# Block-two tile ahead of the last P x V, one bank list, other closing order, last tile in four pieces

### What is the reference?

```python
x = _layernorm(x + _L0_attn_ref(x, wq, wk, wv, wo))
x = _layernorm(x + _L0_ffn_ref(x, W, b, A, B, gate_w, gate_b))

def _L0_attn_ref(x, wq, wk, wv, wo):          # 32 query heads, 8 KV heads, window 1024
    q, k, v = rope(x @ wq), rope(x @ wk), x @ wv
    allowed = (j <= i) & (j > i - 1024)
    attn = softmax(where(allowed, q @ k.T * 128 ** -0.5, neg))
    return (attn @ v) @ wo

def _L0_ffn_ref(x, W, b, A, B, gate_w, gate_b):
    r = RANKS[argmax(x @ gate_w.T + gate_b)]   # top-1 of (8, 16, 32, 64), routing weight 1
    return x @ W.T + b + (x @ A[:r].T) @ B[:, :r].T
```

### What does the change do?

The 64 tiles of the product with wo follow one list of (block, token tile, bank), `WOSEQ`. 28 of the 32 matmuls of tile 3 of block 1 stand between the block-0 work and the last P x V, in bank 5, with block 1's weights waited for chunk by chunk; block 0's tile 5 comes after that tile is finished. Each tile waits for the last earlier user of its own bank. The second layer's first tiles wait for the users of their banks only, not for all 64. Closings 5 and 6 of block 0 stand after the first tile of block 1, closing 7 with those of the first two tiles after the second. SyncE issues the first `um` transpose ahead of the last `z1` transpose. The last token tile's scaling and stores are in four quarters, two of the stores issued by ScalarE.

```diff
-WO0_ORDER = (3, 4, 5, 0, 1, 2, 6, 7)
+def _wo_seq():
+    head = [(0, 3, 3), (0, 4, 4), (0, 0, 0), (0, 1, 1), (0, 2, 2), (0, 6, 6), (0, 7, 7), (1, 3, 5),
+            (0, 5, 3), (1, 4, 4), (1, 0, 0), (1, 1, 1), (1, 2, 2), (1, 5, 6), (1, 6, 7), (1, 7, 5)]
+    for i in range(16, 64):
+        head.append((i // 8, i % 8, head[i - 8][2]))
+    return head
+
+
+WOSEQ = _wo_seq()
+
+
+def wo_bank_free(i):
+    return max([j + 1 for j in range(i) if WOSEQ[j][2] == WOSEQ[i][2]], default=0)
+
+
+def wo_last_use(bk):
+    return 1 + max(i for i in range(64) if WOSEQ[i][2] == bk)
...
-            wo_mm(0, 7, 14, 28).then_inc(s_wf, 3)
+            wo_mm(0, 7, 7, 14, 28).then_inc(s_wf, 3)
+            t.wait_ge(s_exp, NU)
+            wo_mm(1, 3, 5, 0, 28)
             av(127)
-            t.wait_ge(s_exp, NU)
-            for tt in WO0_ORDER:
-                if tt == 3:
-                    t.wait_ge(s_dcp, NP - 2)
-                if tt == 6:
+            for i, (ob, tt, bk) in enumerate(WOSEQ):
+                if i == 0:
                     t.wait_ge(s_dcp, NP - 1)
-                if tt == 2:
+                if i == 4:
                     t.wait_ge(s_dcp, NP)
-                wo_mm(0, tt, 28, 32, first=0 if tt > 5 else 28).then_inc(s_wj, 1)
-            for c in range(4):
-                t.wait_ge(s_w1x[c], 16)
-            for ob in range(1, 8):
-                for tt in range(8):
-                    if ob == 1:
-                        t.wait_ge(s_wev, WO0_ORDER.index(tt) + 1)
-                    else:
-                        t.wait_ge(s_wev, (ob - 1) * 8 + tt + 1)
-                    if tt == 0 and ob > 1:
-                        for c in range(4):
-                            t.wait_ge(s_w[blk_of(ob)][c], 16 * wcount(ob))
-                    wo_mm(ob, tt, 0, 32).then_inc(s_wj, 1)
+                if wo_bank_free(i):
+                    t.wait_ge(s_wev, wo_bank_free(i))
+                if ob > 1 and tt == 0:
+                    for c in range(4):
+                        t.wait_ge(s_w[blk_of(ob)][c], 16 * wcount(ob))
+                if i == 7:
+                    mm = wo_mm(1, 3, 5, 28, 32)
+                elif ob == 0:
+                    mm = wo_mm(0, tt, bk, 28, 32, first=0 if tt > 5 else 28)
+                else:
+                    mm = wo_mm(ob, tt, bk, 0, 32)
+                mm.then_inc(s_wj, 1)
...
-            t.wait_ge(s_wev, 64)
...
                     if ob == 0:
+                        t.wait_ge(s_wev, max(wo_last_use(bk) for bk in ((m % 6,) + ((6 + tt,) if tt < 2 else ())))
+                                  if tt < 6 else 64)
...
-                        if ob == 1 and tt == 0:
-                            for t0 in range(8 - CLOSELAG, 8):
-                                ffn_close(0, t0)
-                        ffn_close(ob, tt)
+                        if m == 8:
+                            ffn_close(0, 5)
+                            ffn_close(0, 6)
+                        elif m == 9:
+                            ffn_close(0, 7)
+                            ffn_close(1, 0)
+                            ffn_close(1, 1)
+                        else:
+                            ffn_close(ob, tt)
...
+                if tt == 7:
+                    for i in range(2):
+                        a.activation(stg(tt, 1024 * i, 1024), zt(tt, 1024 * i, 1024), AF.Identity,
+                                     bias=nbias[:, tt:tt + 1], scale=rstd[:, tt:tt + 1]).then_inc(s_oa, 1)
+                        a.wait_ge(s_oa, 8 + i)
+                        a.dma_start(out=y[896:1024, 1024 * i:1024 * i + 1024],
+                                    in_=stg(tt, 1024 * i, 1024)).then_inc(s_y7, 16)
+                    continue
...
-            for tt in range(8):
+            for tt in range(7):
+                z1_transpose(tt)
+            um_transpose(0)
+            z1_transpose(7)
+            for tt in range(1, 8):
+                um_transpose(tt)
...
+                if tt == 7:
+                    for i in range(2):
+                        s.wait_ge(s_ov, 8 + i)
+                        s.dma_start(out=yr[:, 2048 + 1024 * i:3072 + 1024 * i],
+                                    in_=stg(tt, 2048 + 1024 * i, 1024)).then_inc(s_y[1], 16)
+                    continue
```

More of the change, by code:

```diff
@@ L280, in build_program @@
         s_oa, s_ov = sem("out_scalar"), sem("out_vector")
-        s_y = (sem("y_out0"), sem("y_out1"))
+        s_y, s_y7 = (sem("y_out0"), sem("y_out1")), sem("y_out_last")
         def tensor_program(t):
@@ L433, in tensor_program, with wo_mm @@
                     wo_partial(wo_upto(u), wo_upto(u + 1))
-            def wo_mm(ob, tt, k0, k1, first=0, last=31):
+            def wo_mm(ob, tt, bk, k0, k1, first=0, last=31):
                 for kc in range(k0, k1):
-                    mm = t.matmul(bank(tt), dview[:, kc, tt * 128:(tt + 1) * 128],
+                    if ob == 1 and tt == 3 and kc % 8 == 0:
+                        t.wait_ge(s_w1x[kc // 8], 16)
+                    mm = t.matmul(bank(bk), dview[:, kc, tt * 128:(tt + 1) * 128],
                                   wchunk(ob, kc), start=(kc == first), stop=(kc == last))
@@ L443, in tensor_program @@
             t.wait_ge(s_spd, 5)
-            wo_mm(0, 6, 0, 28)
+            wo_mm(0, 6, 6, 0, 28)
             av(125)
             t.wait_ge(s_spd, 6)
-            wo_mm(0, 7, 0, 14)
+            wo_mm(0, 7, 7, 0, 14)
             av(126)
-            wo_mm(0, 7, 14, 28).then_inc(s_wf, 3)
+            wo_mm(0, 7, 7, 14, 28).then_inc(s_wf, 3)
+            t.wait_ge(s_exp, NU)
+            wo_mm(1, 3, 5, 0, 28)
             av(127)
-            t.wait_ge(s_exp, NU)
-            for tt in WO0_ORDER:
-                if tt == 3:
-                    t.wait_ge(s_dcp, NP - 2)
-                if tt == 6:
+            for i, (ob, tt, bk) in enumerate(WOSEQ):
+                if i == 0:
                     t.wait_ge(s_dcp, NP - 1)
-                if tt == 2:
+                if i == 4:
                     t.wait_ge(s_dcp, NP)
-                wo_mm(0, tt, 28, 32, first=0 if tt > 5 else 28).then_inc(s_wj, 1)
-            for c in range(4):
-                t.wait_ge(s_w1x[c], 16)
-            for ob in range(1, 8):
-                for tt in range(8):
-                    if ob == 1:
-                        t.wait_ge(s_wev, WO0_ORDER.index(tt) + 1)
-                    else:
-                        t.wait_ge(s_wev, (ob - 1) * 8 + tt + 1)
-                    if tt == 0 and ob > 1:
-                        for c in range(4):
-                            t.wait_ge(s_w[blk_of(ob)][c], 16 * wcount(ob))
-                    wo_mm(ob, tt, 0, 32).then_inc(s_wj, 1)
+                if wo_bank_free(i):
[10 more added lines that the diff above has]
+                mm.then_inc(s_wj, 1)
             def ffn_close(ob, tt):
@@ L692, in ln_head @@
                 v.wait_ge(s_lnv, 4 * k + 4)
-            for o in range(64):
-                ob, tt = divmod(o, 8)
+            part_adds = 0
+            for o, (ob, tt, bk) in enumerate(WOSEQ):
                 v.wait_ge(s_wj, o + 1)
-                if ob == 0:
-                    tt = WO0_ORDER[tt]
-                bk = tt
                 z = zt(tt, ob * 512, 512)
@@ L704, in vector_program @@
                     v.tensor_add(part(tt), bank(bk), part(tt)).then_inc(s_wa, 1)
-                    v.wait_ge(s_wa, o + 1)
+                    part_adds += 1
+                    v.wait_ge(s_wa, part_adds)
                     v.tensor_add(z, part(tt), z).then_inc(s_wev, 1)
@@ L754, in vector_program @@
                         v.wait_ge(s_y[tt % 2], 32 * (tt // 2))
-                    v.tensor_scalar(stg(tt, 2048, 2048), zt(tt, 2048, 2048), rstd[:, tt:tt + 1],
-                                    nbias[:, tt:tt + 1], ALU.mult, ALU.add).then_inc(s_ov, 1)
+                    np_ = 2 if tt == 7 else 1
+                    w = 2048 // np_
+                    for i in range(np_):
+                        v.tensor_scalar(stg(tt, 2048 + w * i, w), zt(tt, 2048 + w * i, w), rstd[:, tt:tt + 1],
+                                        nbias[:, tt:tt + 1], ALU.mult, ALU.add).then_inc(s_ov, 1)
         def gpsimd_program(g_):
@@ L802, in ob_chunk_used @@
                 elif o < 8:
-                    g_.wait_ge(s_wj, 8 * (o + 1))
+                    g_.wait_ge(s_wj, 9 if o == 0 else 8 * (o + 1))
                 else:
@@ L855, in gpsimd_program @@
                 chunk_load(0, c, wo_r[3])
-            g_.wait_ge(s_wev, 8)
+            g_.wait_ge(s_wev, 9)
             res_load(2)
@@ L891, in sync_program, with z1_transpose @@
                                       in_=pbuf(u)).then_inc(s_pt[p % NPT][u % 2], 16)
-            for tt in range(8):
+            def z1_transpose(tt):
                 s.wait_ge(s_z1, tt + 1)
@@ L895, in sync_program, with um_transpose @@
                                       in_=zt(tt)).then_inc(s_zt[tt], 16)
-            for tt in range(8):
+            def um_transpose(tt):
```

(3 more changed lines are left out.)

### What did one profiled run look like?

The page is one execution under the profiler, slowest core; times in us unless marked ns, Lnnn a source line. Parts: engine busy times, 40 slices in busy tenths (PEclk is TensorE's granted clock), DMA queues, the critical chain, the costliest instruction groups (busy, mean ns, idle before and its releaser), DMA issues.

```text
span 2135.8 us, 31087 instructions; the slowest of 8 cores (2110.5 to 2135.8 us)
## 1 busy us (share of the span) xinstructions
PE 2064.9 (97%) x10688; PEld 1007.6 (47%) x10688; DVE 997.5 (47%) x2418; ACT 587.2 (27%) x1000; POOL 117.7 (6%) x177
## 2 busy tenths in 40 slices
PE   6999999999999999999997989999999999999997
PEld 2444444555555555555553444444444444444443
DVE  0040027888888878787878732211225121111124
ACT  0050035555555656555555400000000000000003
POOL 4000000000000000000000010000000000000000
PEclk9999999999999999999999999999999999999999
DMA  9993958888878888888887999356649544444417
GB/s 151 169 171 57 165 106 139 139 134 142 145 142 138 134 147 143 148 134 140 140 148 124 171 126 163 54 94 94 93 73 188 100 81 79 79 79 79 68 32 295
DMA packets 398746, 267.19 MB, mean 125 GB/s; under 512 B 349568, under 2 KB 357888, under 8 KB 396544
## 3 DMA queue, kind: packets, MB, share of 16 engines
q0 software_dynamic: 49744, 162.11, 46.4%
q1 hardware_dynamic: 348848, 103.10, 26.8%
HBM read 324.24 MB, written 16.78 MB: 160 GB/s over the span
## 4 chain that ended last, share of the span: by engine, by line
PE 85%; DMA 6%; SPq 3%; DVE 3%; issue 2%; ACT 1%; POOL 0%; DVEq 0%; ACTq 0%; POOLq 0%
PE PS L356 25%; PE PS L494 19%; PE PS L437 18%; PE PS L287 6%; PE PS L411 5%; PE PS L338 5%; DMA R<-R 4%; PE PS L390 2%; DMA R<-wquad 2%; SPq L894 2%; PE PS L391 2%; SPq L890 1%; DVE PS L630 1%; ACT R L567 1%; PE PS L476 1%
## 5 line engine op out<-in xcount | busy, mean ns | idle before, releaser
L356 PE MATMUL PS<-XB,R 128*128 128x512 bf16 x2816 | 665.4, 379 | 0.7 <-ACT R L538 0.7
L494 PE MATMUL PS<-R,KV 128*128 128x512 bf16 x2048 | 463.4, 381 | 1.5 <-DVE XB L708 1.5
L356 PEld LDWEIGHTS PS<-XB,R 128*128 128x128 bf16 x2816 | 265.7, 98 | 254.3 <-issue 2.0
L567 ACT ACTIVATE R<-PS,nmax 128x1152 bf16<-128x1152 f32 x256 | 312.0, 1219 | 243.1 <-DVE rcp L643 194.8
L437 PE MATMUL PS<-R,KV 128*128 128x512 bf16 x1624 | 352.3, 380 | 0.0
L494 PEld LDWEIGHTS PS<-R,KV 128*128 128x128 bf16 x2048 | 201.3, 98 | 246.3 <-issue 7.5
L437 PEld LDWEIGHTS PS<-R,KV 128*128 128x128 bf16 x1624 | 159.3, 98 | 192.1 <-issue 1.8
L635 DVE TENSOR_SCALAR_CACHE_REDUCE PS<-PS,nmid 128x256 f32<-128x256 f32 (+6 forms) x224 | 199.9, 892 | 43.1 <-DVE PS L630 43.1
L287 PE MATMUL PS<-XB,R 128*128 128x512 bf16 x768 | 170.3, 384 | 21.3 <-DMA R<-wquad 21.3
L739 DVE TENSOR_TENSOR XB<-PS,XB 128x512 bf16<-128x512 f32 x64 | 44.2, 690 | 295.6 <-PE PS L476 295.6
L708 DVE TENSOR_TENSOR XB<-PS,XB 128x512 bf16<-128x512 f32 x58 | 40.1, 691 | 276.0 <-PE PS L437 276.0
(11 more groups left out here) (78 smaller groups left out, 1369.5 us busy)
## 6 DMA issues: line engine op xcount, KB each, us to landing
R<-wsl POOLq DMA_DIRECT2D x44, 1024.0 KB, 8.9
R<-w_r POOLq DMA_DIRECT2D x32, 1024.0 KB, 16.9
R<-wo_r POOLq DMA_DIRECT2D x28, 1024.0 KB, 18.4
R<-wquad POOLq DMA_DIRECT2D x16, 1024.0 KB, 31.8
y<-R SPq DMA_DIRECT2D x16, 1024.0 KB, 5.1
XB<-xt POOLq DMA_DIRECT2D x16, 512.0 KB, 41.2
XB<-xt POOLq DMA_DIRECT2D x4, 2048.0 KB, 25.1
XB<-xo POOLq DMA_DIRECT2D x8, 1024.0 KB, 30.3
```

Of the source, the lines that this page charges most:

```text
L356: mm = t.matmul(bank(6 + n % 2), slot_w(i, kc), XB[:, kc * 1024 + half * 512:kc * 1024 + half * 512 + 512], start=(kc == 0), stop=(kc == D ...
L494: mm = t.matmul(bank(m % 6), zst, wchunk(ob + 8, kc), start=(kc == 0), stop=False)
L567: a.activation(pbuf(u), PS[:, sbuf0(u):sbuf0(u) + KW], AF.Exp, bias=nmax[:, u % 2:u % 2 + 1], scale=-1.0, accum_out=sums[:, u % 2:u % 2 + ...
```

### How fast was the old version?

| what | value |
|---|---|
| time, median of 3 executions | 2138.1 us |
| time, lowest and highest | 2136.88 and 2335.14 us |
| profiled execution: its own time | 2137.59 us |
| profiled execution: span of core 0, the slowest | 2135.8 us |
| spans of the 8 cores | 2135.8, 2129.5, 2110.5, 2129.0, 2116.8, 2125.6, 2125.6, 2118.9 us |
| TensorE busy | 2064.9 us, 97% of the span |
| VectorE busy | 997.5 us, 47% |
| ScalarE busy | 587.2 us, 27% |
| chain that ended last, by engine | PE 85%, DMA 6%, SyncE's queue 3%, VectorE 3%, issue 2%, ScalarE 1% |

### Faster or slower?

The kernel needs nearly the same time, 0.41% less.

| what | before | after |
|---|---|---|
| ratio of the times, 95% interval | | 0.9959 (0.994 to 0.9978) |
| time, median | 2137.7 us of 15 executions | 2129.3 us of 16 executions |
| lowest and highest of these | 2130.77 and 2145.09 us | 2116.83 and 2141.73 us |
| profiled execution: time, span of the slowest core | 2137.59, 2135.8 us (core 0) | 2139.89, 2138.2 us (core 1) |

In some executions of either kernel the cores of one die ran at a lower granted clock (those took up to 2503.12 us); the times, the ratio and the core spans given here are of executions, or of dies, without that.

The account below looks back on a forecast made before the run. TensorE was taken to bound the kernel, busy 97% of the span. Waits of 10.1 us, slow matmuls of 5.5 and the tail's 1.0 sum to 16.6 us, taking 2138.1 to about 2121.5 us, between 2113 and 2131 us.

Parts of the forecast that it names:

- wait of 2.4 us for the bank of block 1, and slow matmuls behind it: Product with wo: block 1's wait for the addition freeing its bank goes, 2.4 us, plus 1.8 us of slow matmuls.
- wait of 1.5 us for the last addition: Second layer's start: its wait for the very last addition goes, 1.5 us, with nothing added for slow matmuls.
- closings' two waits for `um`, and slow matmuls behind them: Second layer's low-rank closings: 6.2 us in two waits go, plus 2.2 and an estimated 1.5 us of slow matmuls.
- last tile in four pieces: At the end: one ScalarE scaling of 2.09 us becomes two of about half; an earlier store saves 1.0 us.
- other cores may have fewer of these waits: Other cores, ending up to 25 us earlier, may have fewer waits, leaving less of the gain; not sized.
- The feared way to slower: Last `z1` transpose and block 1's last weight chunk come late, some 10 us each, about 2142 us; over 2% slower 0.02.
- The wait of 4.39 us: In front of the last P x V but one, ahead of the moved matmuls; forecast to stay, so nothing taken off.

Follow-up runs that it names:

- The partial kernels: Kernel after with closings, um/z1 transposes and last tile put back: 2135.35 us; kernel before with only closings and transpose order changed: 2138.79 us.

### Why was the prediction right in direction and too large in size?

The main cause of the outcome: the change takes up to four short stalls of TensorE (for a PSUM bank, for the last addition, and one or two for the transposed `um`) off the path to the end, behind the attention, and that is worth about 10 us on an ordinary core: the median of the eight cores from the first wo matmul behind the attention to the end fell from 894.3 to 883.8 us, and with the change all eight lie within 0.7 us. The measured ratio of 0.9959, 8.7 us, has an interval of 4.7 to 12.8 us (2137.7 us times 0.006 and 0.0022), which holds these 10 us. With the loads of wo's block 1, beside which single cores become late, cut to an eighth, kernels with and without the change differ by 10.1 us at the median core span.

The forecast added up 16.6 us from the waits of core 0, the slowest in the profiled execution. For core 0 itself that is what happened: it lost 22.9 us, 6.4 us of them a wait for transposed P, and slow matmuls behind it, that nothing in the change touches, which leaves 16.5 us. The other cores had less to lose, and core 0 is not always the last: in five other executions of the kernel before it was core 3, 4, 5 or 6. Stage by stage, as forecast, as measured on core 0, and as the median saving of the eight cores (their sum is some 10 us):

| step of the prediction | forecast, us | core 0 | median of the cores |
|---|---|---|---|
| wait of 2.4 us for the bank of block 1, and slow matmuls behind it | 4.2 | 4.2 | 3.3 |
| wait of 1.5 us for the last addition | 1.5 | 1.7 | 1.7 |
| closings' two waits for `um`, and slow matmuls behind them | 9.9 | 10.7 | 4.4 |
| last tile in four pieces | 1.0 | -0.2 | 0.5 |

**The step that failed is the size of the closings' term.** The closings are the last matmuls of the second layer's banks, which add the low-rank update and the bias and waited for its transposed product `um`. The prediction took 6.2 us of these waits and 3.7 us of slow matmuls behind them off. The waits were 6.2 us on core 0 alone, and 1.9 to 4.3 us on the others; the second of the two, of some 4 us, was on cores 0 and 6 only. On core 0 the second layer from its first matmul to PE's end fell from 474.6 to 463.9 us, by 10.7 us; on the other seven cores it stood at 465.9 to 470.4 us before, so there were 2.0 to 6.5 us to win. With the reordered closings alone, put into the kernel before, it took 463.9 us on every core, so the mechanism was right. The prediction did say that other cores may have fewer of these waits, but priced its sum by the core with the most.

**The wait of block 1's first tile for its bank**, which the prediction took off with 1.8 us of slow matmuls behind it, was on all cores (2.4 us), but the slow matmuls were not. The kernel before, first core 3, whose wait ends at 1261.5 us, and then core 7, whose wait ends at 1250.5 us (stretch; its length, busy time of PE, weight loads, DVE, ACT and POOL, granted clock, DMA share, GB/s); of each the 29 us around the wait and the 2.5 us behind it:

```profile
1246.00:1275.00 29.00, 26.61 (x126) 12.44 (x125) 15.91 (x24) 0.77 (x2) 8.78 (x12) 0.94 0.80 134
1261.50:1264.00 2.50, 2.48 (x6) 0.86 (x7) 2.29 (x4) 0.00 (x0) 0.00 (x0) 0.50 1.07 167
...
1246.00:1275.00 29.00, 26.62 (x124) 11.92 (x123) 15.22 (x23) 0.00 (x0) 4.81 (x7) 1.00 1.04 172
1250.50:1253.00 2.50, 2.50 (x12) 1.13 (x13) 2.29 (x4) 0.00 (x0) 0.00 (x0) 1.00 1.07 210
```

After the same 2.4 us of idle time TensorE was granted the lower of its two levels (1.2 of 2.4 GHz, 0.50 above) for a while on four of the eight cores and kept the full one on the other four; the first four took 1.7 us longer from the last P x V to the last wo matmul (397.8 against 396.1 us). The same wait slowed the 32 matmuls behind it on three of eight cores in the kernel before with the loads of wo's block 1 cut to an eighth, and on five of eight with the closings alone changed (8.65 to 8.76 us for them against 7.07 us), so twelve of 24 in all. The Trainium skill, "TensorE: Matmul & The Clock Gate", section "What's actually happening", says that the throttled clock is the default and activity releases it; the trace agrees for the first four, and shows that a wait of this length does not always bring it back.

**The last tile in four pieces** gave 0.5 us and not the 1.0 us that an earlier store was to bring. ScalarE's one pass of 2.09 us became two of 1.24 us with 0.51 us between them, so the last store was issued 3.48 us after the norm's last scalar and not 2.58 us (2133.49 - 2130.01; 2104.61 - 2102.03 on a core of the kernel before). The pieces start the first store earlier and the last one later; what makes up for it is the smaller last piece, whose end, and with it the end of the span, came 4.7 us after its issue, against 5.9 us (2138.2 - 2133.49; 2110.5 - 2104.61).

**The feared way to slower did not come.** The prediction feared that the last normalised tile, transposed behind a `um` transpose, and block 1's last weight chunk would come late. On no core after did PE wait for either. The wait of 4.39 us in front of the last P x V but one, which the prediction left standing, is on two of the eight cores before (6.4 us on core 1) and, at 0.5 us, on one after; it is one more place where the transposes of P come late.

**What made the executions scatter** from 2116.83 to 2141.73 us lies upstream: in the traced executions single cores lose some 10 to 25 us in the last attention steps, where the transposes of P stand beside the loads of wo's block 1. In the profile after, two late cores (1 and 3) reached the first wo matmul behind the attention at 1254.1 and 1248.4 us, the others at 1222.8 to 1230.0 us; their longest transpose landed after 34.4 and 33.1 us, that of the others after 14.3 us at most. With those loads cut to an eighth, no core was late there in the kernel with the change (2116.79 us) or without it (2128.13 and 2129.51 us): the last 16 attention steps took 50.9 to 52.1 us on the twelve cores with complete records, and 52.0 to 77.3 us on 24 such cores of the four kernels with whole loads.

### What carries over to other kernels?

On a program of several cores, price a change on every core's trace and take the middle; the slowest core's waits are partly why it is the slowest, and the next execution may have another. Cut each span at the last point that the change cannot reach: the part behind it agreed within 0.7 us here, while whole executions scatter by 25 us. Close stalls that stand one behind the other together, and read the second when only the first is closed: with the new list of tiles put in alone, the closings waited 8.5 and 8.6 us on two of eight cores, and nothing of the time won was left there. Whether the time won became that wait was not shown.

### What did the runs show of the hardware?

Two of the eight cores after, 1 and 3, had a stretch of 32 us in which their DMA engines were busy (shares 1.28 and 1.21) and moved 81 and 90 GB/s, where core 2 moved 176 GB/s with a share of 1.03. The partial kernels had them too (75 and 54 GB/s on core 5 with the closings alone changed, in 1216 to 1230 and 1223 to 1237 us). The kernel before had a short one, at another place: core 0, 1226 to 1240 us (stretch; its length, busy time of PE, weight loads, DVE, ACT and POOL, granted clock, DMA share, GB/s):

```profile
1226.00:1240.00 14.00, 13.18 (x60) 6.04 (x57) 1.10 (x7) 2.56 (x5) 0.00 (x0) 0.88 1.37 108
```

With the four loads of wo's block 1 cut to an eighth, none of the 16 traced cores had such a stretch between 1160 and 1258 us: in 14 us the share was 1.22 at most, and where it was above 1.17 at least 135 GB/s were moved. What slows the transfers down on just these cores, whether at the memory that they read or in how the engines mix transposes and loads, was not tried and stays open.
